# Row numbers read in place by the gathers of the second edge stage, and unread matmuls ahead of TensorE's waits

### Which function is being tuned?

```python
h_all = jnp.einsum('nf,rof->rno', x, W).reshape(r, n, h, d)      # 8 relations, 8 heads x 32
h_src = h_all[edge_type, src]                                    # the gather
h_dst = h_all[edge_type, dst]
scores = jnp.einsum('ehd,hd->eh', h_src, attn_src) + jnp.einsum('ehd,hd->eh', h_dst, attn_dst)
scores = jnp.where(scores > 0, scores, NEG_SLOPE * scores)
amax = jnp.maximum(jax.ops.segment_max(scores, dst, num_segments=n), 0.0)
w = jnp.exp(scores - amax[dst])
denom = jax.ops.segment_sum(w, dst, num_segments=n) + 1e-12
out = jax.ops.segment_sum(h_src * (w / denom[dst])[..., None], dst, num_segments=n)
```

### What was edited?

GpSimd's program is written out for all 22 groups, with fixed numbers in place of a loop. The copy into `ixr`, its wait and the wait for a slot's previous gather are gone; the row numbers are read from `tab_ix`, and the wait for summed messages stands before every second gather. TensorE gets up to 6 matmuls of bf16 with 512 columns ahead of its waits for the messages 0, 4, 6, 10, 12 and 14 of a group, 17 in all. They write to the bank of `pw` that the next message overwrites and are read by nobody. The wait for that bank moves ahead of them. The load of TensorE's registers with the next group's tile numbers moves from the score matmuls to before message 12.

```diff
-            ixr = sb(ctx, "ixr1", [P, 2, GU], U32)
...
+            FILL = {0: 6, 4: 2, 6: 2, 10: 1, 12: 4, 14: 2}
...
-                    def gather(n, b, u):
-
-                        first = isinstance(u, int) and u == 0
-                        if not first:
-                            for j in range(GU):
-                                pool.wait_ge(g_in[b][j], u * 16)
-                        pool.sem_inc(s["gate_1"], 1)
-                        pool.tensor_copy(ixr[:, b, :], m.tab_ix[:, bass.ds(n * GU, GU)]).then_inc(s["indices_copied"], 1)
-                        pool.wait_ge(s["indices_copied"], n + 1)
-                        pool.sem_inc(s["gate_1"], 1)
+                    for n in range(GROUPS):
                         for j in range(GU):
-                            if not first:
+                            t = n * GU + j
+                            if n >= 2 and j % 2 == 0:
                                 pool.wait_ge(s["summed"], (n - 2) * (GU // 2) + j // 2 + 1)
                                 pool.sem_inc(s["gate_1"], 1)
-                            pool.indirect_dma_start(G[:, b, j, :], None, T_dram,
-                                                    bass.IndirectOffsetOnAxis(ap=ixr[:, b, j:j + 1], axis=0)
-                                                    ).then_inc(g_in[b][j], 16)
-
-                    gather(0, 0, 0)
-                    gather(1, 1, 0)
-                    gather(2, 0, 1)
-                    with pool.Fori(1, GROUPS // 2 - 1) as i:
-                        gather(i * 2 + 1, 1, i)
-                        gather(i * 2 + 2, 0, i + 1)
-                    gather(GROUPS - 1, 1, GROUPS // 2 - 1)
+                            pool.indirect_dma_start(G[:, n % 2, j, :], None, T_dram,
+                                                    bass.IndirectOffsetOnAxis(ap=m.tab_ix[:, t:t + 1], axis=0)
+                                                    ).then_inc(g_in[n % 2][j], 16)
...
+                        group = n
+
+                        def keep_busy(bank, times):
+                            for _ in range(times):
+                                mm(pw[:, bank, :], ident_b[:, :], m.sdt[:, 0:8, 0, :])
+
...
-                                if k == 0:
+                                if k == 0 and isinstance(group, int) and group < 1:
                                     load_tiles(pe, regs, n)
...
+                            if j % 2 == 0:
+                                wait_count(pe, s["accumulated"], (n - 1) * (GU // 2) + j // 2 - 1)
+                                keep_busy(j // 2 % 2, FILL.get(j, 0))
+                            if nxt and j == 12:
+                                load_tiles(pe, regs, n + 1)
                             if j % CH == 0:
                                 pe.wait_ge(s["messages"], (n - 1) * (GU // CH) + j // CH + 1)
...
-                            if j % 2 == 0:
-                                wait_count(pe, s["accumulated"], (n - 1) * (GU // 2) + j // 2 - 1)
```

### What did one profiled run look like?

How to read it: one execution, slowest core, us unless ns; L and a number is a source line. 1 busy time by engine, 2 the same in 40 slices (tenths; PEclk the granted TensorE clock), 3 DMA queues, 4 the chain that set the end, 5 groups by cost and what they waited for, 6 DMA issues and landing times. The chain is left out here.

```text
span 1622.9 us, 30324 instructions
## 1 busy us (share of the span) xinstructions
PE 1363.6 (84%) x6912; PEld 955.8 (59%) x6913; DVE 1125.8 (69%) x2052; ACT 870.4 (54%) x2145; POOL 796.3 (49%) x809
## 2 busy tenths in 40 slices
PE   6979999999999999859999999946777777777761
PEld 2456767676767777634666788834544555455541
DVE  5369999999999999863444422226777777777767
ACT  2367777777777777711221222256655556556622
POOL 2046666666666666610000100047777777777723
PEclk9989999999999999989999999967898888897966
DMA  4257676767676767764000144333333333333541
GB/s 160 98 143 199 189 201 188 196 188 196 189 189 194 195 191 196 170 199 158 1 1 0 54 144 151 134 117 98 101 97 94 99 97 100 97 100 94 94 42 63
DMA packets 156727, 211.73 MB, mean 130 GB/s; under 512 B 65476, under 2 KB 116872, under 8 KB 156168
## 3 DMA queue, kind: packets, MB, share of 16 engines
q0 software_dynamic: 45056, 139.90, 32.1%
q1 hardware_dynamic: 108216, 64.97, 13.8%
q10 hardware_dynamic: 3408, 6.29, 1.1%
HBM read 181.66 MB, written 29.43 MB: 130 GB/s over the span
## 5 line engine op out<-in xcount | busy, mean ns | idle before, releaser
L640 POOL DMA_INDIRECT G<-A_table,ixr x352 | 392.1, 1114 | 202.4 <-DVE hb L682 95.7
L1236 POOL DMA_INDIRECT G<-L_table,ixr x352 | 355.2, 1009 | 125.0 <-issue 90.9
L1502 PE MATMUL pw<-G,ohf 128*128 128x264 f32 x704 | 270.6, 492 | 82.7 <-DVE G L1277 81.0
L778 PE MATMUL pz<-w1e,ep 128*128 128x512 f32 x704 | 235.1, 415 | 8.5 <-DVE G L674 7.8
L674 DVE TENSOR_TENSOR G<-pz,G 128x1024 f32<-128x1024 f32 x176 | 215.0, 1221 | 30.0 <-PE pz L780 16.5
L780 PE MATMUL pz<-B,ohT 128*128 x704 | 220.0, 394 | 0.0
L1502 PEld LDWEIGHTS pw<-G,ohf 128*128 128x128 f32 x704 | 131.9, 227 | 128.9 <-issue 60.1
L792 PE MATMUL pp<-hb,oh 128*128 128x512 f32 x616 | 174.1, 404 | 32.0 <-DVE hb L682 32.0
L682 DVE SCALAR_TENSOR_TENSOR hb<-G,hb 128x1024 fp32r<-128x1024 f32 x154 | 188.0, 1221 | 2.0
L737 ACT ACTIVATE hb<-G 128x1024 fp32r<-128x1024 f32 x154 | 161.2, 1047 | 2.6 <-DVE G L674 2.6
L792 PEld LDWEIGHTS pp<-hb,oh 128*128 128x128 f32 x616 | 110.1, 188 | 81.4 <-DVE hb L682 40.4
(11 more groups left out here) (214 smaller groups left out, 1980.3 us busy)
## 6 DMA issues: line engine op xcount, KB each, us to landing
ef<-in_efT SPq DMA_DIRECT2D x178, 128.0 KB, 3.3
L_table<-row SPq DMA_DIRECT2D x20, 1056.0 KB, 4.6
G<-A_table,ixr POOLq DMA_INDIRECT x352, 4.0
G<-L_table,ixr POOLq DMA_INDIRECT x352, 2.8
A_table<-Ab ACTq DMA_DIRECT2D x20, 256.0 KB, 2.0
meta_b<-in_meta SPq DMA_DIRECT2D x184, 4.0 KB
xTs<-in_xT SPq DMA_DIRECT2D x1, 2560.0 KB, 10.0
xs<-in_x SPq DMA_DIRECT2D x1, 2560.0 KB, 19.3
```

The source lines that it names most:

```text
L640: pool.indirect_dma_start(G[:, j % GR, :], None, A_dram, bass.IndirectOffsetOnAxis(ap=ixr[:, j:j + 1], axis=0)).then_inc(g_in[j % GR], 16)
L778: mm(z, ep[:, j // CE % 2, j % CE * P:(j % CE + 1) * P], m.w1e[:, w, :], start=(w == 0), stop=False)
L1236: pool.indirect_dma_start(G[:, b, j, :], None, T_dram, bass.IndirectOffsetOnAxis(ap=ixr[:, b, j:j + 1], axis=0)).then_inc(g_in[b][j], 16)
L1502: last = mm(pw[:, j // 2 % 2, 0:ROW], ohf[:, 1 - b, j, :], G[:, 1 - b, j, :], start=(j % 2 == 0), stop=(j % 2 == 1))
```

### How long did it take before?

| | |
|---|---|
| time, median of 3 (lowest, highest) | 1621.46 us (1617.84, 1625.14) |
| profiled execution: time, span | 1624.7 us, 1622.9 us |
| stretch 1300 to 1400 us: busy PE, DVE, ACT, POOL | 76.16, 72.54, 58.87, 74.39 us |
| same stretch: granted clock of TensorE, DMA share | 0.85, 0.37 |
| stretch 1400 to 1500 us: busy PE, DVE, ACT, POOL | 78.49, 75.29, 60.28, 73.40 us |
| same stretch: granted clock of TensorE | 0.86 |

### What happened to the run time?

Faster: a run takes 1.5% less time than it did.

The changed kernel takes 1597.26 us, median of 4 runs (1595.73 to 1598.90), against 1621.88 us of the kernel before: 24.6 us less, a ratio of 0.985 with a 95% interval of 0.9828 to 0.9871. The profiled execution has a span of 1596.4 us.

A forecast was written before the change was run, and what follows sets the result against it. The prediction took GpSimd's gathers and the loop through TensorE and VectorE, running close together, to bound the second edge stage. With nearly all of GpSimd's 27 us showing, 1621 - 24 = 1597 us, 8 in 10 between 1586 and 1612.

The forecast's parts named there:

- GpSimd's gain: GpSimd in the second edge stage: removing the copy saves 20 x 1.24 us plus about 2 for the first two groups, 27 us.
- That the other loop had to follow: Second edge stage: the loop through TensorE and VectorE runs close to GpSimd's pace and must also shorten for GpSimd's gain to show.
- Two microseconds per group back from the clock through the unread matmuls: TensorE in the second edge stage: estimated 2 us per group back from the granted clock, which averaged 0.85 there.
- the 0.85 us stall at the register load: TensorE stands 0.85 us at its register load; the unread matmuls should hide it.
- the longer wait of 2.7 to 3.2 us: TensorE stands this long before each group's first messages; the unread matmuls should fill it.
- The loop's 21 us: TensorE's loop after the change was put near 21 us per group, so nearly all of GpSimd's gain shows.
- The price of an unread matmul: TensorE: 11 unread matmuls outside the long wait cost about 0.2 us each, part of them in waits anyway.
- the slower case: 17 unread matmuls at 0.415 us, 7.1 us per group against 5.4 idle, delay messages: 37 us, 1658 us; chance of slower 0.05.

### Why was the prediction right in its sum and wrong in one of its terms?

**The outcome and its cause.** The change took the kernel from 1621.88 to 1597.26 us because it lifted two limits that lay within some 0.2 us of each other: GpSimd's pace of about 21.9 us per group of 16 gathers (the period with only TensorE's part changed, where VectorE waits for gathers), and the loop through TensorE and VectorE of about 22.1 us (the period with only the gathers changed, where VectorE waits for none and GpSimd for TensorE). GpSimd came to 20.9 us because the copy of row numbers is gone, and the loop to 20.8 us because TensorE no longer stands at the register load and its clock falls far less. Written-out gathers with TensorE's program unchanged gave 1615.93 us; TensorE's part with the old gathers gave 1617.54 us. Each alone brings 5 or 3 us, both together 24.6. The forecast was 1597 us.

**GpSimd's gain: right.** The prediction took a pitch of 1.31 us per gather, 20.94 us per group, once the copy of row numbers was gone. The trace after has 20.90 us per group. That the copy with its waits was the cost is shown by putting it alone back into the changed kernel: 1616.93 us, with 2.39 us between the two gathers around a copy where 1.25 us is usual.

**That the other loop had to follow: right, and it decided the sum.** By itself GpSimd's gain was worth 27 us in the forecast, and 5 us were measured while TensorE's loop stood at 22.06 us. With the change that loop came to at most 20.8 us, as a run with one gather of 16 left out in each of the last 20 groups shows (1588.16 us, 20.77 us per group). Since that is just below GpSimd's 20.90, nearly all of the gain shows, as forecast.

**Two microseconds per group back from the clock through the unread matmuls: too large.** With the gathers written out and the register load left in its place, the unread matmuls shorten the period from 22.06 to 21.26 us: 0.8 us per group, their own price included, and 1600.33 us for the kernel. Nor were they needed for most of the gain. Moving the register load without a single unread matmul gave 1600.21 us, with a period of 21.02 us; the 17 unread matmuls on top of it gave 3 us in the whole kernel, 0.15 us per group. Either cure is enough, because GpSimd's pace is reached with either: it stands nowhere longer than 0.4 us between two gathers in these two kernels, and up to 1.6 us with the gathers alone.

The prediction read the 0.85 us stall at the register load only as something to hide, and looked for the clock's loss behind the longer wait of 2.7 to 3.2 us. The stall costs a group about 0.4 us directly, and with the gathers alone the clock falls to 1.2 GHz behind it in 5 of 20 groups, which costs 1.2 us each. The low clock behind the long wait is real (0.50 from 1308.8 to 1314.2 us before). With the load moved and no unread matmuls it is still there, for 3.4 us in most groups, and that kernel is within 3 us of the changed one all the same.

**The loop's 21 us: partly luck.** The prediction gave no time for TensorE's loop before the change, and its two terms, 2 us back and up to 2.2 us of unread matmuls outside the long wait, leave anything between no gain and 2 us. That the loop came near 21 us was a choice within this, and the register load, which had no term of its own, brought a part of it.

**The price of an unread matmul: right.** The estimate was 0.2 us. Six of them take 1.46 us on the timeline, the last of them 0.385 by the page's mean, so (1.46 - 0.385) / 5 = 0.215 us from one to the next. The page's mean is a latency and not a price, so the 7.1 us per group of the slower case, 17 times 0.415 us, never arose: 17 x 0.215 is 3.7 us, less than the 5.4 us per group that TensorE was idle before. The Trainium skill, "TensorE: Matmul & The Clock Gate", section "Wait — 56ns, not 53.3ns?", gives 215.7 ns from start to start for 512 columns at the full clock; the trace agrees with its 0.215 us.

### What carries over to other kernels?

When two engines have nearly the same period, a change to one of them measures as almost nothing, and that says nothing against it: here 5 and 3 us each alone, 24.6 together. Before adding work to keep TensorE's clock up, look for a stall in its own program; moving 16 register loads by one message did as much as 17 unread matmuls per group. A small copy that gathers wait for is priced by the distance between the gathers around it (2.39 us where 1.25 is usual) and not by its busy time of 0.2 to 0.56 us.

### What did the runs show of the hardware that was not expected?

The same stall of 0.85 us at the register load is followed by a fall of the granted clock in some groups and not in others of one and the same execution: 0.72 in the stretch 1295.8 to 1302.0 us and 1.00 from 1318.9 to 1324.0 us with the gathers written out and TensorE's program unchanged. Why is open. Gathers with fixed row-number addresses start as far apart as those in a loop with addresses from a register: 0.30 us behind the end of the one before in both.
